# Adding up a mixture's outputs transposed, in two column halves of the array, with one fold to tokens

**Profile.** The page is one execution under the profiler, slowest core; times in us unless marked ns, Lnnn a source line. Parts: engine busy times, 40 slices in busy tenths (PEclk is TensorE's granted clock), DMA queues, the critical chain, the costliest instruction groups (busy, mean ns, idle before and its releaser), DMA issues. The chain is left out here.

```text
span 4447.6 us, 54233 instructions
## 1 busy us (share of the span) xinstructions
PE 4012.9 (90%) x18144; PEld 2224.1 (50%) x18144; DVE 3169.0 (71%) x8796; ACT 2189.7 (49%) x3717; POOL 127.7 (3%) x268
## 2 busy tenths in 40 slices
PE   0679879798897984799999999999999999999998
PEld 0455556555555553355555455555455554455554
DVE  5366766767576664677787787777777777777776
ACT  2234343543444421455655555555555555555654
POOL 0000000000000000000000000000000000000000
PEclk9979878898897987799999999999999999999999
DMA  4000000000000000000000000000000000000000
GB/s 115 0 7 7 1 7 1 7 1 7 7 1 7 1 7 3 26 22 5 24 5 4 24 5 5 23 5 3 24 5 5 23 4 5 24 4 5 24 5 12
DMA packets 23345, 51.79 MB, mean 12 GB/s; under 512 B 10880, under 2 KB 19328, under 8 KB 20608
## 3 DMA queue, kind: packets, MB, share of 16 engines
q1 hardware_dynamic: 22720, 45.87, 3.4%
q10 hardware_dynamic: 320, 2.10, 0.2%
HBM read 46.91 MB, written 1.05 MB: 11 GB/s over the span
## 5 line engine op out<-in xcount | busy, mean ns | idle before, releaser
L1629 PE MATMUL ps<-wts,table 128*128 128x512 f32 x4096 | 1929.7, 594 | 0.0
L1703 ACT ACTIVATE exps<-ps,shift 128x1024 f32<-128x1024 f32 x1024 | 1140.1, 1114 | 1085.2 <-PE ps L1615 1085.2
L1748 DVE SCALAR_TENSOR_TENSOR wts<-ps,exps 128x1024 f32<-128x1024 f32 x1024 | 1253.9, 1224 | 544.9 <-issue 192.5
L1629 PEld LDWEIGHTS ps<-wts,table 128*128 128x128 f32 x4096 | 781.1, 191 | 643.5 <-issue 493.7
L1615 PE MATMUL ps<-mixes,sel 128*128 128x512 f16 x2048 | 616.0, 383 | 27.1 <-issue 14.4
L1078 PE MATMUL ps<-path,tree_w 128*128 128x512 f16 x2040 | 484.4, 387 | 17.9 <-DVE path L1263 16.8
L1615 PEld LDWEIGHTS ps<-mixes,sel 128*128 128x128 f16 x2048 | 185.7, 100 | 354.7 <-issue 312.6
L1078 PEld LDWEIGHTS ps<-path,tree_w 128*128 128x128 f16 x2040 | 198.9, 100 | 252.1 <-issue 20.4
L1257 DVE TENSOR_TENSOR path<-path,turn 128x2048 f16<-128x2048 f16 x224 | 267.8, 1222 | 44.0 <-PE ps L1078 40.2
L614 DVE TENSOR_TENSOR room<-room,ps 128x512 f32<-128x512 f32 x96 | 66.1, 688 | 152.1 <-PE ps L503 152.0
L1725 POOL COPY x<-input_all 128x512 f16<-128x512 f16 x66 | 40.3, 611 | 3785.4 <-PE ps L1569 1793.8
(11 more groups left out here) (276 smaller groups left out, 4876.5 us busy)
## 6 DMA issues: line engine op xcount, KB each, us to landing
table<-table_dram SPq DMA_DIRECT2D x9, 2048.0 KB, 7.8
front<-head_dram SPq DMA_DIRECT2D x66, 128.0 KB, 2.1
path<-tree_w_dram SPq DMA_DIRECT2D x12, 512.0 KB, 6.9
room<-win_dram SPq DMA_DIRECT2D x9, 640.0 KB, 4.0
path<-tree_w_dram ACTq DMA_DIRECT2D x4, 512.0 KB, 19.7
path<-wide_dram SPq DMA_DIRECT2D x1, 1920.0 KB, 11.9
packed<-pack_dram SPq DMA_DIRECT2D x1, 1774.0 KB, 21.9
wo<-head_dram SPq DMA_DIRECT2D x64, 16.0 KB, 2.0
```

The costliest lines, as they stand in the source:

```text
L1629: pe.matmul(m.ps[:, 4 + u % 2, :], m.table[:, table, c * 128:(c + 1) * 128], m.wts[:, (u * CHUNKS + c) % RING, :], start=c == 0, stop=c == ...
L1703: a.activation(m.exps[:, at, :].rearrange("p k t -> p (k t)"), m.ps[:, at, :].rearrange("p k t -> p (k t)"), ACT.Exp, bias=m.shift[:, 0:1] ...
L1748: v.scalar_tensor_tensor(flat(m.wts[:, at, :]), flat(m.ps[:, sums, :]), 0.0, flat(m.exps[:, sums, :]), ALU.is_ge, ALU.mult).then_inc(s["we ...
```

**Old kernel.**

- median of 3 runs: 4474.49 us (4453.47 to 4475.43)
- profiled execution, its own time: 4449.38 us
- its span, mean granted TensorE clock: 4447.6 us, 0.936
- TensorE busy (matmul): 4012.9 us, 90%
- TensorE busy (weight load): 2224.1 us, 50%
- VectorE busy: 3169.0 us, 71%
- ScalarE busy: 2189.7 us, 49%

**Computes.**

```python
# mixture of layer 0 (layer 1: the same with hidden size 128, one expert a unit)
logits = tokens @ router_w.T
rw, re = top_k(softmax(logits), 2);  rw = rw / rw.sum(-1)
combine = zeros((N, 8)).at[arange(N)[:, None], re].set(rw)
out = tokens
for e in range(8):
    h = gelu(tokens @ w1[e] + b1[e], approximate=False)
    out = out + combine[:, e:e + 1] * (h @ w2[e] + b2[e])
```

**Modification.** Each pair of units now adds into the two halves of PSUM's partitions: `w2` (128x64) of one unit is the stationary operand in columns 0 to 63 of the array, that of the other in columns 64 to 127, and the activations move, 512 columns at a time. The sum in bank 2 is so transposed (features by tokens) and in two halves. At the end of a mixture ScalarE copies it to SBUF, and four matmuls with it as stationary operand and `halves` (two identities, one above the other) as moving operand turn it to tokens and add the halves, in bank 0, on top of the bias term, which is no longer added at the start but at the end. The order of the steps of all engines is another one.

```diff
--- before.py
+++ after.py
@@ -459,13 +459,13 @@
 
         norm.src, norm.dst = s.n, m.n2
         first = Norm(m, s, name + "_first", s.h, s.n, None)
-    logits, shifted, exped, hidden, acted, spreads, weighted, out, weighed, wturned, wcopied, own = (m.sem(f"{name}_{x}") for x in (
-        "logits", "logits_shifted", "exp", "hidden", "gelu", "weights_spread", "hidden_weighted", "out", "expert_weights",
+    logits, shifted, exped, hidden, acted, spreads, weighted, summed, sum_copied, out, weighed, wturned, wcopied, own = (m.sem(f"{name}_{x}") for x in (
+        "logits", "logits_shifted", "exp", "hidden", "gelu", "weights_spread", "hidden_weighted", "summed", "sum_copied", "out", "expert_weights",
         "weights_turned", "weights_copied", "dve"))
     w1 = m.wide16[f"m{which}_w1"]
     b1, w2 = (m.w[f"m{which}_{x}"] for x in ("b1", "w2"))
     lg, mx, wt, tmp = (m.gate[:, i] for i in range(4))
-    act = m.room[:, 4:12]
+    act, sumT = m.room[:, 4:12], m.room[:, 0, :]
     turned = m.ps[:, 2, 0:TOK // 2].bitcast(F16)
     at0 = 5.5 if which else 0
     hidden_at = [at0 + 11 + 1.3 * u for u in range(units)]
@@ -502,13 +502,15 @@
                 pe.wait_ge(weighted, u)
             pe.matmul(m.ps[:, 1, :], of_unit(u), m.weightsT[:], start=True, stop=True).then_inc(spreads, 1)
 
-        def add_unit(u):
-            pe.wait_ge(weighted, u + 1)
-            for b in range(GS):
-                last = pe.matmul(m.ps[:, 2, b * F:(b + 1) * F], act[:, u, b * T:(b + 1) * T], w2[:, u * F:(u + 1) * F],
-                                 start=False, stop=u == units - 1 and b == GS - 1)
-            if u == units - 1:
-                last.then_inc(out, 1)
+        def add_units(first):
+
+            pe.wait_ge(weighted, first + 2)
+            for half in range(2):
+                u = first + half
+                last = pe.matmul(m.ps[half * F:(half + 1) * F, 2, :], w2[:, u * F:(u + 1) * F], act[:, u, :],
+                                 start=first == 0, stop=first == units - 2)
+            if first == units - 2:
+                last.then_inc(summed, 1)
 
         turn_at = spread_at[0] - 2.5
         ahead = [u for u in range(units) if hidden_at[u] - 1 <= turn_at]
@@ -529,14 +531,21 @@
                 if u == 0:
                     pe.wait_ge(wcopied, 1)
                 spread_unit(u)
-                if u == 0:
-                    for b in range(GS):
-                        for part in range(2):
-                            pe.matmul(m.ps[:, 2, b * F:(b + 1) * F], m.weightsT[:, b * T:(b + 1) * T], m.b2[which][:, part, :],
-                                      start=b == part == 0, stop=False)
-            if u:
+            if u and u % 2 == 0:
                 yield spread_at[u - 1] + 1.3
-                add_unit(u - 1)
+                add_units(u - 2)
+        yield spread_at[-1] + 2.2
+        pe.wait_ge(acted, units)
+        for b in range(GS):
+            for part in range(2):
+                pe.matmul(m.ps[:, 0, b * F:(b + 1) * F], m.weightsT[:, b * T:(b + 1) * T], m.b2[which][:, part, :],
+                          start=b == part == 0, stop=False)
+        yield spread_at[-1] + 3.2
+        pe.wait_ge(sum_copied, 1)
+        for b in range(GS):
+            last = pe.matmul(m.ps[:, 0, b * F:(b + 1) * F], sumT[:, b * T:(b + 1) * T], m.halves[:],
+                             start=False, stop=b == GS - 1)
+        last.then_inc(out, 1)
 
     def scalar(a):
         if which:
@@ -566,6 +575,9 @@
         if hidden_at[-1] < spread_at[0] - 1:
             yield spread_at[0] - 1
             copy_weights()
+        yield spread_at[-1] + 2.4
+        a.wait_ge(summed, 1)
+        a.copy(sumT, m.ps[:, 2, :]).then_inc(sum_copied, 1)
 
     def vector(v):
         link = chain_of(v, own)
@@ -612,9 +624,9 @@
             v.wait_ge(spreads, u + 1)
             v.wait_ge(acted, u + 1)
             v.tensor_tensor(act[:, u, :], act[:, u, :], m.ps[:, 1, :], ALU.mult).then_inc(weighted, 1)
-        yield spread_at[-1] + 3
+        yield spread_at[-1] + 4.3
         v.wait_ge(out, 1)
-        link(v.tensor_tensor(s.h[:], s.h[:], m.ps[:, 2, 0:GS * F].rearrange("p (b f) -> p b f", b=GS), ALU.add))
+        link(v.tensor_tensor(s.h[:], s.h[:], m.ps[:, 0, 0:GS * F].rearrange("p (b f) -> p b f", b=GS), ALU.add))
 
     return Programs(tensor, scalar, vector)
 
@@ -1450,13 +1462,13 @@
 
 ORDER = {
     "tensor":
-        "bbbbbbfbbbbbbbbbbfbfffbbbbfbfbbbbbfbbffbbbbbfbfbffbfbbffbffbfffbbbbfbfbfbbbfbfbbbbbbbfbbfbfbfbfbffbf"
-        "fffffffffffffffffffbbbbfbbbbbfbfffbfffffbfbbffbbbffbbffbbbbbbbbbbbbffbbbffbbbfffbfb",
+        "fbbbbbbffffbbbfbfbbbbbbbfbfbbfbbfbbbfbbffbbbfbbfbbffbfbffbfbbbbbbbfbfbfbbbfbfbbbbbbbfbfbfbbfbfbffbff"
+        "bffbbfffffbfffbfffbbbbbfbffbfbbffbbbffbfbffffbfffffbbbffbbbbffbbbbbffbbbbfbfbfbfb",
     "scalar":
-        "bbbbbbfbbbbbbbffbfbbfbbbfbbfffbbffffffffffffffbbfffffffffbbffbbbffbffbffbbfbbfbbbbfbfbbfbf",
+        "bfbbbffbfbbfbbbbbbfbfbbffbfbbfbbffbbffffffffffffbbfffffffbbbbbfbfbfbfbffbbbffbbfffbfbfbffbfb",
     "vector":
-        "bbfffbbbbfbbbbfbfbfbfbfbbbbffbbbfffbfbfbfbfbbbbbbbfbfbffbffbfbbbbfbbfbbffbfffbbbbffbfbffffffffffffff"
-        "bbffbffffffbffbbffbbffbbbbffbbbbbbfffbfffbffbf",
+        "fffbfbfffbfbfbbbbffbbbfbfbbfbfbbbffbfbbbbbfbfbfbbfbbbbfbfbfbbbbbfbbfbbffffbfbbbfffbbbbffffffffbbfbff"
+        "bfbffbffbffffffbbbbffffbffbbffbfffbbbfffbbffbf",
 }
 
 FRONT = ((0, layer0_tokens), (13.5, layer0_attention), (32, layer0_mixture), (57, layer1_attention), (76, layer1_mixture),
```

**Estimate beforehand.** TensorE was taken to bound the grouped stage; 34 us saved over eight groups, less 8 us for partial losses such as longer mixture ends, gave net 26 us: 4448 us, range 4408 to 4482 us.

**After the run.** Run time went up by 0.87%.

| | kernel before | changed kernel |
|---|---|---|
| median | 4465.28 us (7 runs, 4451.08 to 4475.43) | 4499.39 us (7 runs, 4494.43 to 4517.17) |
| ratio, 95% interval | 1 | 1.0087 [1.0062, 1.0112] |
| profiled execution's span, mean granted clock | 4447.6 us, 0.936 | 4513.4 us, 0.921 |

The change made the kernel slower by 0.87%, some 34 us by the medians. The two profiled executions differ by more, 66 us, as the one of the kernel before (4449.38 us) lies at the fast end of its range, so what follows uses them for where time goes, and the medians for how much.

A forecast was written before the change was run, and what follows sets the result against it.

The forecast's parts named there:

- the column halves run side by side: Grouped stage's transposed sum: matmuls in the two column halves overlap, so a pair takes 1.09 us at full clock, not 1.88.
- The way to a slower kernel that was named: Grouped stage: halves don't overlap and two folds a group add 8 x 2.8 us, about 4500 us; chance of slower 0.09.
- TensorE saves 34 us in all: Grouped stage's sums: a group falls from 16.5 to 12.2 us, 4.3 us less, giving 34 us over eight groups.
- the longer end of a mixture costs 8 us: Mixture ends: extra ScalarE copy and fold, about 1.5 us each time where exposed; 8 us taken off for partial loss.
- TensorE bounds the grouped stage, so what it saves comes off the end: Grouped stage: TensorE, busy 177.14 of 200 us, bounds the time; VectorE's multiply waits for its spread, not the reverse.
- the new interleaving may add or take some microseconds a group: Grouped stage: the new step order of all engines may shift time some microseconds a group, either way.
- time at the clock as it was: Grouped stage: full-clock durations scaled to the mean pace, a pair from 1.09 to about 1.58 us; granted clock 0.87.

**Why the prediction was wrong.**

The forecast was 4448 us, 26 us less than the median then known; the kernel took 4499.39 us against 4465.28 us.

**Main cause.** The loss is time at the lower TensorE clock in the loop of the grouped stage. The median of the mean granted clock was 0.932 in 38 executions of the kernel before and 0.923 in seven of the changed one, while span times clock was 4158 to 4167 us and 4147 to 4162 us; that clock ratio is worth about 43 us, and 34 were lost. In the profiles an iteration is 166 us by length times granted clock in both kernels (191.1 x 0.87 and 198.1 x 0.84), but the iterations were granted 0.85 to 0.87 before and 0.79 to 0.84 after, and six of them took 1214.7 instead of 1151.3 us, 63 of the 66 us between the two profiled spans.

The clock can fall as far without the new instructions. It shows in four ways. The kernel before, unchanged, took 4447.69 us at clock 0.937 and 4493.04 us at 0.927 in different executions. A delay of 1.765 us an iteration in the kernel before, with nothing else touched, cost 46 us in place of 12.4. A kernel with the new code and part of the old interleaving alternated between 191.9 us at 0.88 and 204.1 us at 0.81 from one iteration to the next. And the stretch from 36 to 50 us into an iteration, in which TensorE does the same work after the same start of the iteration, ran at 0.50 in one of six iterations of the kernel before and in all six with the new code under the old interleaving; 14 us at the half clock cost 7 us. A shift in time can thus bring such losses, and this change shifts the work. By the Trainium skill (TensorE: Matmul & The Clock Gate, "Part 1: The HAM clock gate") activity is judged over a free-running window that does not start anew with the kernel, so that the same work can see the change of clock at different places; the alternating iterations agree with that.

**What stays open.** Why the changed kernel was granted less is not shown. The new code was the slower one in all three comparisons at equal interleaving, by 23, 36 and 6 us (plain, with matmuls in the idle time, and with the delay), the 36 us with overlapping ranges, and with four interleavings under it the medians were 4484 to 4499 us, all above that of the kernel before. It may draw worse placements in time by chance, or its waits inside the mixture may make the lower clock more likely; these runs do not part the two.

**Step: the column halves run side by side.** Right. The forecast took 1.09 us for a pair of units from the norm's double turn; the pair took 1.08 us at full clock. The way to a slower kernel that was named, halves that don't overlap, did not happen, and the kernel was slower all the same; that the 4500 us named for it is nearly what was measured is a coincidence. The Trainium skill (TensorEngine Tiling (Array Packing), "When to Use Tiling") has a twofold tiling for a stationary operand of 64 columns; the trace agrees, since four records of 0.47 us each, as the 512-column f32 matmuls of the second stage take, would be 1.88 us in a row instead of 1.08.

**Step: TensorE saves 34 us in all.** About right in size. By busy time the saving was larger: the sum fell from 132.2 us to 57.2 us and 18.7 us for the fold, 56 us, since a pair took 1.19 us on average and a fold 1.17, where the forecast had 1.58 and 1.38. Its factor to the mean pace, 1.38 by 0.95 = 1.45, set a busy length against a distance between starts, and a clock of 0.87 makes 1.15. But busy time also moves with the clock: the same 768 records took 124.0 us in the kernel before with the delay. From start to start at the full clock it is 12 units at 0.95 us against six pairs at 1.01 us and two folds at 0.95 us, 11.4 against 8.0 us, so 3.4 us an iteration and 27 us for eight groups.

**Step: the longer end of a mixture costs 8 us.** Not confirmed. The copy took 0.585 us and a fold 1.10 us at the full clock, but in the changed kernel TensorE sat idle 0.3 us in all in front of the fold, 0.2 of it for the ScalarE copy. What the longer end cost in later waits was not separated.

**Step: TensorE bounds the grouped stage, so what it saves comes off the end.** This step failed. It was read from the busy share of a stretch as long as a whole iteration (177 of 200 us) and from a row in which VectorE's multiply waits for TensorE's spread. In the mixture, once TensorE has less to do, the limit is another: the chain of spread, VectorE's multiply of 0.69 us, next spread. Before, the sum of a unit filled TensorE's time while VectorE multiplied, so that no wait for VectorE showed there. With the sums halved and the interleaving as it was, TensorE waited 1.7 us in front of spreads and 1.6 us in front of sums for VectorE, and 0.7 us more for Gelu, 4.0 us an iteration for 3.4 us saved. The changed kernel's own interleaving fills these waits with tree matmuls, and none of them is left among the waits of the iteration that starts at 1061.1 us; but TensorE waits elsewhere in it, above all 11.9 us at the head for the token norm, where its longest wait before was 8.5 us, for a norm of the back layers:

```profile
PE ps L365 <- DVE small L342: 11.9, 1, 11.9
```

In all it was idle 26.2 of 198.1 us in that iteration, and 22.9 of 191.1 us before: 3.3 us more, about what the sums had saved.

**Step: the new interleaving may add or take some microseconds a group.** Right for this change: with the new code, the old interleaving took 4488.11 us and the new one 4499.39, 11 us more, 1.6 us for each of the seven passes of the loop. Put on the old code, with its additional steps placed beside their neighbours, the new interleaving cost 91 us (4556.17 us against 4465.4).

**Step: time at the clock as it was.** The forecast scaled full-clock durations to the mean pace of the old trace and kept that pace. This step failed too, and it was the one that decided: the pace did not stay. The mean granted clock of the profiled executions went from 0.936 to 0.921, and the medians over all executions from 0.932 to 0.923, about 43 us. The forecast gave this no term.

**What to carry to other kernels.**

In a loop whose TensorE clock changes between its levels within each iteration, compare iterations by length times granted clock, and by the clock itself, before looking for a cause in instructions: the first says roughly what the edit did to the work, the second what the clock made of it. A time saved on the busiest engine has to be followed to the next wait in that very stretch, since the busy share of a long stretch hides a chain between two engines. And before a small loss or gain is put down to an edit, try the old kernel with a harmless delay of the same size; where 12 us of delay cost 46 us, and the unchanged kernel varies by 1% from one execution to the next, differences of 0.5% say little on the edit.

**What the runs showed of the hardware.**

- At the head of an iteration TensorE was busy 13.57 of 30.7 us and its clock was 0.50. With 29 more matmuls there it was busy 18.16 us and the clock was 0.73; three of five executions, with work whose results nobody uses, were faster than the median of the kernel without it (4420.95 to 4448.61 us against 4469.43), two were slower (4490.56 and 4497.99 us).
- The clock fell to 0.50 for 17 us in a stretch in which TensorE was busy without a gap, as its records show (17.00 of 17.00 us), and stayed at 1.00 in the same stretch of another execution. A full busy row is no proof of the full clock.
- A pair of 64-column stationary operands with 512 moving f32 columns took 1.08 us at the full clock (1.01 us from start to start) and 1.98 us at the half one, where the same two sums made of 64-column moves took 1.10 us each at the full clock (0.95 us from start to start).
